# A pipelined attention group: other beats for the two portions without second-pass units and for the value blocks

### What does this kernel compute?

```python
xn = _layernorm(x)                         # x: (4, 1024, 256) float32
q, k, v = (xn @ W for W in (Wq, Wk, Wv))   # 16 heads of 16
scores = where(causal, einsum('bqhd,bkhd->bhqk', q, k), -inf)
attn = softmax(scores / 4, axis=-1)
ctx = einsum('bhqk,bkhd->bqhd', attn, v) @ Wo + bo
h = silu(xn @ lut[gate_idx].T) * (xn @ lut[up_idx].T)     # 256 -> 688
out = x + ctx + h @ lut[down_idx].T
```

### Which lines change?

The rule that spread the portions by the length of the maxima is replaced by a fixed list: beats 8 and 16 have none, where it had been beats 5 and 15. Nine of the ten numbers in VALUE_BEAT change (a number of 20 or more falls in the next group). Derived from them: the units done before the turn go from 28 to 30, and ScalarE's two copies of the context come before unit 6 (was 8) and before unit 16 (was 18).

```diff
-TURN_UNIT = 28
+
+ALONE = (8, 16)
+TURN_BEAT = 15
+TURN_UNIT = PAIR * (TURN_BEAT + 1 - sum(b <= TURN_BEAT for b in ALONE))
...
-VALUE_BEAT = [6, 8, 9, 12, 13, 15, 17, 19, 21, 23]
+VALUE_BEAT = [6, 7, 7, 10, 11, 13, 15, 17, 19, 22]
...
-    max_time = [2 * len(MU[2 * i][3]) * MU[2 * i][2] + 150 for i in range(NMP)]
     order = [(1, i) for i in range(HEAD, NMP)] + [(2, i) for i in range(HEAD)]
-    steps, maxed, s = [], 0, 0
+    steps, s = [], 0
     for b, (ahead, i) in enumerate(order):
-        paired = s < NSP and s * sum(max_time) <= (maxed + max_time[i] / 2) * NSP
-        steps.append(("beat", ahead, i, s if paired else None))
-        s += paired
-        maxed += max_time[i]
-        if (ahead, i) == (2, 1):
-            assert 2 * s == TURN_UNIT, s
+        steps.append(("beat", ahead, i, None if b in ALONE else s))
+        s += b not in ALONE
+        if b == TURN_BEAT:
+            assert (ahead, i) == (2, 1)
             steps.append(("turn", 1))
```

### Where does the old version spend its time?

One profiled execution on the slowest core, in us unless ns is written; L12 is line 12 of the kernel. 1 busy time (PEld: TensorE's weight loads), 2 busy tenths in 40 slices (PEclk: granted clock), 3 DMA queues, 4 the chain that ended last, 5 costly groups with the idle time before them and its releaser, 6 DMA issues.

```text
span 776.6 us, 16093 instructions
## 1 busy us (share of the span) xinstructions
PE 727.4 (94%) x6208; PEld 498.1 (64%) x6208; DVE 535.6 (69%) x657; ACT 436.0 (56%) x801; POOL 488.2 (63%) x187
## 2 busy tenths in 40 slices
PE   3998989998999999999999999899999999999998
PEld 2886755555545555555555555454478988998897
DVE  5676987887778777878788878778027665466453
ACT  3664427677667666667776767767941333224312
POOL 3530699999999999999999999300025433143300
PEclk9999997999999999999999999999999999999999
DMA  8899985526616635624733742710163224422300
GB/s 267 314 325 369 356 273 77 87 62 102 96 47 108 99 61 91 120 44 87 125 56 73 123 72 58 121 57 3 35 209 117 97 78 137 131 68 80 133 27 27
DMA packets 69824, 93.47 MB, mean 120 GB/s; under 512 B 24352, under 2 KB 47232, under 8 KB 69760
## 3 DMA queue, kind: packets, MB, share of 16 engines
q1 hardware_dynamic: 66048, 88.94, 46.9%
q10 hardware_dynamic: 3712, 3.67, 1.6%
HBM read 53.94 MB, written 38.01 MB: 118 GB/s over the span
## 4 chain that ended last, share of the span: by engine, by line
PE 78%; DMA 7%; DVE 6%; ACT 5%; issue 2%; SPq 1%; POOL 0%; ACTq 0%; DVEq 0%
PE ps L526 32%; PE ps L712 18%; PE ps L620 17%; PE ps L606 6%; PE ps L631 5%; DVE mx L997 4%; DMA context<-ctx_sb 4%; ACT ering L878 4%; DMA xn_turned<-xt 1%; DMA qk_parts<-parts 1%; SPq L408 1%; DMA xin<-in_L_attn_x 1%; PE ps L537 0%; PE ps L698 0%; PE ps L787 0%
## 5 line engine op out<-in xcount | busy, mean ns | idle before, releaser
L997 DVE TENSOR_REDUCE mx<-ps 128x2 f32<-128x1024 f32 (+2 forms) x320 | 347.7, 1115 | 90.2 <-PE ps L606 53.1
L878 ACT ACTIVATE ering<-ps 128x512 f32<-128x512 f32 x576 | 301.2, 615 | 129.3 <-PE ps L606 89.4
L620 PE MATMUL ps<-kst,qst 48*128 48x512 f32 (+3 forms) x768 | 245.2, 418 | 27.5 <-DVE mx L997 16.7
L631 PE MATMUL ps<-qst,kst 50*128 50x512 f32 (+3 forms) x768 | 238.8, 401 | 0.6 <-ACT ering L878 0.6
L1157 POOL TENSOR_SCALAR lut_tmp<-idx,lut_b 128x1408 f32<-128x1408 int32 (+1 forms) x45 | 232.5, 5168 | 4.6
L620 PEld LDWEIGHTS ps<-kst,qst 48*128 48x128 f32 x768 | 117.5, 190 | 152.7 <-DVE mx L997 94.9
L712 PE MATMUL ps<-ering,vg 128*32 128x512 f32 (+3 forms) x1536 | 164.8, 517 | 0.7 <-ACT ctx_sb L884 0.5
L1159 POOL TENSOR_TENSOR wf<-wf,lut_tmp 128x1408 f32<-128x1408 f32 (+1 forms) x45 | 147.9, 3286 | 3.8
L631 PEld LDWEIGHTS ps<-qst,kst 50*128 50x128 f32 x768 | 121.0, 189 | 9.1 <-ACT ering L878 6.9
L606 PE MATMUL ps<-mask_qk,ident_b 64*128 64x128 bf16 (+2 forms) x768 | 95.8, 226 | 0.0
L606 PE MATMUL ps<-mask_kq,ident_b 64*128 64x128 bf16 (+2 forms) x640 | 93.1, 237 | 0.0
(11 more groups left out here) (88 smaller groups left out, 986.2 us busy)
## 6 DMA issues: line engine op xcount, KB each, us to landing
qk_parts<-parts SPq DMA_DIRECT2D x32, 512.0 KB, 7.9
qst<-qk_parts SPq DMA_DIRECT2D x96, 128.0 KB, 4.7
kst<-qk_parts SPq DMA_DIRECT2D x96, 128.0 KB, 7.2
context<-ctx_sb SPq DMA_DIRECT2D x16, 512.0 KB, 7.0
xn_turned<-xt SPq DMA_DIRECT2D x8, 512.0 KB, 8.4
v_rows<-v_sb SPq DMA_DIRECT2D x8, 512.0 KB, 6.6
vg<-v_rows SPq DMA_DIRECT2D x32, 128.0 KB, 6.7
xt<-xn_turned SPq DMA_DIRECT2D x8, 512.0 KB, 3.4
```

The lines of the kernel that those rows point to most:

```text
L620: return nc.tensor.matmul(ps_m[i % MBANKS][:, p, o * w:(o + 1) * w], qst[r][rows, heads[o] // PAIR, qb * P:(qb + 1) * P], kst[r][rows, hea ...
L631: return nc.tensor.matmul(unit_bank(r, g, u)[:, col:col + w], kst[r][rows, h // PAIR, j * P:(j + 1) * P], qst[r][rows, h // PAIR, q0:q0 + ...
L878: nc.scalar.activation(ering[:, u % ERING], unit_bank(r, g, u), ACT.Exp, scale=SCALE).then_inc(exp_done, 1)
L997: nc.vector.tensor_reduce(dst, ps_m[i % MBANKS][:, :, 0:n * w].rearrange("p e (h k) -> p e h k", k=w), AX.X, ALU.max).then_inc(reduced, 1)
```

### How fast was the old version?

| what | before |
|---|---|
| time, median of 3 runs | 776.09 us (775.5 to 784.88) |
| the profiled execution: its time, its span | 778.4 us, 776.6 us |
| busy share of the span: PE, DVE, ACT, POOL | 94%, 69%, 56%, 63% |
| window 336 to 364 us (one group): PE, DVE, ACT busy, granted clock | 26.48, 22.34, 19.83 us, 1.00 |
| window 280 to 308 us: the same | 26.15, 20.96, 18.48 us, 0.94 |
| the reduction of pair 0 begins (DVE timeline), three groups in a row | 279.85, 309.69, 337.68 us |
| SyncE issues the first of the twelve loads, two groups in a row | 286.50, 316.34 us |
| context store, issue to landing, in the group at 308 to 337 us | 6.7 us |
| context store over all groups, min, median, max | 2.6, 7.0, 8.4 us |
| loads of kst, issue to landing, in the group at 308 to 337 us | 7.2 us |
| stretches of over 8 us that the chain of waits gives to the context store | at 179.33, 208.04, 294.04 and 491.89 us |
| single value blocks that take 1.87 us or more in the chain | at 219.04, 305.24 and 503.23 us |

### What was expected?

TensorE was taken to bound phase 2 (busy 26.5 of 28.0 us a group). Thirteen loading groups at 1.3 + 0.8 us cost 27, less 7 for waits already paid and some 3 gained: +17, 793 us, likely 770 to 811.

### Faster or slower?

The kernel now needs 2.6% more time.

| what | before | after |
|---|---|---|
| time, median of the runs made together | 777.53 us | 798.6 us (790.88 to 820.11) |
| ratio after/before, 95% interval | | 1.0262 (1.0223 to 1.0301) |
| the profiled execution: its time, its span | 778.4, 776.6 us | 798.7, 796.9 us |
| PE busy, mean granted clock | 727.4 us, 0.981 | 745.4 us, 0.952 |
| start of the loads of the second group to those of the fourteenth (12 groups) | 143.80 to 484.35: 340.6 us | 143.58 to 507.93: 364.4 us |

The interval leaves out one disturbed run, the one at 820.11 us. The kernel is 2.6% slower. The whole loss lies in the groups that load: 12 of them take 23.8 us more. What follows them takes 3.3 us less.

What follows compares the result with a forecast made beforehand.

Steps and rivals of the forecast that it cites:

- the gap after beat 5: TensorE in phase 2: 0.78 us gap after beat 5, which has no portion; a portion put there should remove it.
- the copy would come too early: ScalarE's lower context copy: v2 done at about load + 12, so ScalarE stands until the store lands at 14.3.
- the store's landing, at load + 14.3 us: Context store behind twelve loads on one queue: landing at load + 14.3 us, set by the loads, not its issue.
- the stop adds 1.3 us a group at full clock: Three banks let PE go only halfway into beat 10; a group takes 29.3 us, 1.3 more.
- 15.5 + 12.5 + 1.1: Group sum: PE goes on until about 15.5 us, what follows took 12.5, and now also holds v7 (1.09).
- the clock adds 0.8 us a group: PE's clock mostly fell after a copy's wait, value blocks 1.94 us instead of 1.09; 0.8 us a group added.
- the groups without loads gain some 3 us: Groups that issue no loads: some 3 us gained in all, subtracted from the loss.
- the thirteen: Groups with loads, all counted as paying for stop and clock: 27 us together.
- The total: Whole kernel: +17 us, 793 us predicted; slower by over 2% had chance 0.55.
- The strongest other way: Store issued some 2 us earlier lands 2 us earlier; copy hardly waits, about 0.6 us a group won: 762 us.

### Why the kernel is slower, and where the prediction was right and wrong

The main cause is one wait. ScalarE's copy of the lower half of a group's context needs the context store of the group before to have landed, as both use one tile. By moving value blocks (the matmuls with v) the change made this copy ready 12.6 us after the group's first load ("load + 12.6") instead of 15.2, while the store, behind twelve loads on the same queue, landed 12.4 to 14.9 us after it. TensorE ran out of free banks and stopped, and after four of the stops its clock fell to half. With a second context tile and nothing else changed, the changed kernel took 766.7 us instead of 798.6, with no such fall. Of the 33 us that 12 groups lost in the profiled execution, 10.6 are the stops and 22.2 the clock.

The beats below are the 20 steps, numbered from 0, into which TensorE's work on a group is laid out; value block 2 is the one that the lower copy follows.

- **That the gap after beat 5, which had held no second-pass work, goes: right.** TensorE stood for 0.78 us there and no longer does (0.18 us is left). With it a group without a wait takes 27.6 us instead of 28.0. A wait of 0.4 us for VectorE before beat 10 is new.
- **That the copy would come too early: right, with its size a little off.** I had value block 2 done at about load + 12 us; the copy was ready at 12.6.
- **That the store's landing, at load + 14.3 us, is set by the loads and not by its own issue: right in kind, too simple in size.** With the store issued ahead of the loads it landed in 3.2 us (median) instead of 7.4. But the 14.3 was read from one group; the landings before were at load + 13.9 to 15.9, and after the change, with the issue 1.6 us sooner, at 12.4 to 14.9, by the medians 0.8 us sooner. Four of the twelve copies came 0.5 us or less behind their own value block.
- **That the stop adds 1.3 us a group at full clock: mis-sized.** This term put the group at 29.3 us; its own parts, 15.5 + 12.5 + 1.1, give 29.1. The stops cost 0.9 us on average (10.6 in 12 groups) on top of 27.6, which is 28.5. Part of the miss is the landings, which came at load + 13.9 on average and not at 14.3. The other part is what follows: the group whose copy began at load + 14.56 took 29.1 us, where the parts of the sum, moved to that copy, give 29.4.
- **That the clock adds 0.8 us a group: mis-sized the other way.** It was 1.85 us a group (22.2 in 12) in the profiled execution. The prediction does not say how it made up the 0.8. The group before that it reads was 1.84 us over 28.0, of which 0.74 was the stop, so a fall had cost some 1.1 us there, and three of the four waits before were followed by one. In the changed kernel only four groups in twelve had a fall, but each cost 4.0 to 7.9 us on top of the stop: by the windows the clock was at half for some 10 to 21 us each time, against 3.4 us before.
- **That the groups without loads gain some 3 us: too high.** From the transfers of the maxima behind the last loads to the end it took 267.5 us before (509.08 to 776.6) and 266.5 after (530.39 to 796.9). The term also held one loading group too many: in the last of the thirteen the copy did not wait for the store.
- **The total: partly luck.** The misses of the stop and of the clock nearly cancel: 30.1 us a group forecast, 30.4 measured. That 793 us came so near to 798.6 is owed to this, and not to a right price of the stop or of the clock.
- **The strongest other way, a store that lands 2 us sooner because it is issued sooner (762 us): happened in part, without its result.** The store did land sooner, by about 0.8 us, but the copy was ready 2.6 us sooner. The 762 is near what the order gives without the wait (766.7 us).

The Trainium skill's page TensorE: Matmul & The Clock Gate, section HAM oscillation — how this bites in real kernels, describes a kernel in which the wait for the next transfer brings the clock down each time. The trace agrees in kind and not in "each time": after stops of 1.06, 1.50, 1.53 and 1.57 us, each of them a wait for exponentials held up by the context store, value blocks went from 1.10 to 1.94 us; after stops of 0.27 to 0.86 and of 1.19 us they did not.

### What carries over to other kernels?

Before work is moved ahead, look for the waits that its consumer has besides the one in view: here the copy was bound to value block 2 with a margin of 0.9 us (in the group at 308 to 337 us) to a transfer, and the profile before showed it as four short waits of 2.3 us in all. A transfer's landing is counted from what stands ahead of it on its queue and not only from its issue: issued 1.6 us sooner behind the same loads, this one landed 0.8 us sooner. When a tile is read by a transfer and rewritten soon after, try a second tile together with the reordering: the same order was 2.6% slower with one and 1.0% faster with two.

### What did the runs show of the hardware?

A short stop of TensorE can be followed by a loss of several times its length, and not in proportion to it. In the changed kernel a stop of 1.50 us was followed by a long stretch at half clock (window, length, busy times, granted clock, DMA share, GB/s):

```profile
299.00:303.00 4.00, 2.50 (x12) 0.56 (x12) 1.90 (x2) 2.60 (x5) 3.92 (x2) 0.73 0.32 70
303.00:307.00 4.00, 4.00 (x25) 1.99 (x22) 1.23 (x1) 1.61 (x3) 3.90 (x2) 0.50 0.00 0
307.00:311.00 4.00, 4.00 (x26) 2.01 (x23) 2.65 (x3) 1.75 (x4) 3.92 (x2) 0.50 0.02 4
311.00:315.00 4.00, 4.00 (x32) 2.18 (x29) 2.04 (x4) 2.39 (x4) 3.90 (x2) 0.56 0.00 0
315.00:319.00 4.00, 4.00 (x54) 2.59 (x50) 2.79 (x4) 2.04 (x4) 3.92 (x2) 1.00 0.04 8
```

From 303 us on TensorE is busy all the time and still runs at 1.2 GHz; by the clocks of the rows it was at half for some 13.7 us before it got 2.4 GHz back, and the group lost 5.1 us to it. In the kernel before, after a stop of 0.74 us that ended at 303.28 us, TensorE had its clock back after some 3.4 us, though it was just as busy:

```profile
304.00:308.00 4.00, 4.00 (x24) 1.73 (x24) 2.27 (x2) 1.98 (x5) 3.90 (x2) 0.57 0.00 0
308.00:312.00 4.00, 4.00 (x46) 2.08 (x43) 3.57 (x6) 1.97 (x4) 3.92 (x2) 1.00 0.01 4
```

The length of the stop decides neither whether the clock falls nor for how long: 1.06 us was followed by the longest low stretch (some 21 us, in the group at 347 us), 1.19 us by none, and with two tiles and only the value blocks moved one of 0.44 us for VectorE was followed by some 3 us at half clock. What else decides is open; it was not tried. The runs of the changed kernel also spread more (790.9 to 798.7 us, mean clock 0.968 to 0.952) than those with two tiles (766.4 to 768.0); that the falls are the reason is argued from these clocks.
